# A vision-transformer layer: the first two patch tiles and the embedding weights loaded in thirds

**Trace summary.** The page is one execution under the profiler, slowest core; times in us unless marked ns, Lnnn a source line. Parts: engine busy times, 40 slices in busy tenths (PEclk is TensorE's granted clock), DMA queues, the critical chain, the costliest instruction groups (busy, mean ns, idle before and its releaser), DMA issues.

```text
span 182.3 us, 4150 instructions
## 1 busy us (share of the span) xinstructions
PE 172.9 (95%) x1525; PEld 157.6 (86%) x1525; DVE 119.6 (66%) x280; ACT 109.9 (60%) x379; POOL 86.3 (47%) x81
## 2 busy tenths in 40 slices
PE   7999999999999999999999999989999999999960
PEld 2799877999988888887989899879899999999960
DVE  0856674891358777789856789889648665665620
ACT  3166793365586766668949343785855865766600
POOL 1058979695032333346541054204508458298633
PEclk9999999999999999999999999999999999999998
DMA  5999956746700000029310069999039999222212
GB/s 161 376 410 412 368 158 168 187 93 210 252 4 0 0 4 0 5 36 390 101 75 36 0 185 296 353 384 302 2 66 387 268 311 374 49 22 25 22 22 22
DMA packets 17601, 29.78 MB, mean 163 GB/s; under 512 B 1730, under 2 KB 13186, under 8 KB 17489
## 3 DMA queue, kind: packets, MB, share of 16 engines
q1 hardware_dynamic: 16270, 27.82, 46.2%
q0 software_dynamic: 896, 0.79, 3.5%
q10 hardware_dynamic: 416, 0.92, 1.5%
HBM read 25.70 MB, written 1.39 MB: 149 GB/s over the span
## 4 chain that ended last, share of the span: by engine, by line
PE 68%; DVE 10%; ACT 9%; DMA 5%; issue 3%; SPq 1%; POOLq 1%; POOL 1%; DVEq 0%; ACTq 0%
PE bank L1326 16%; PE bank L1070 12%; PE bank L1342 11%; PE bank L1172 8%; ACT e_sb L532 6%; PE bank L1044 5%; PE bank L1152 4%; DMA patches_sb<-patches 4%; PE bank L1135 3%; PE bank L1211 3%; PE bank L1123 2%; DMA out<-y_sb,row_at 2%; DVE ln_sb L670 1%; DVE neg_max L726 1%; DVE eT_sb L736 1%
## 5 line engine op out<-in xcount | busy, mean ns | idle before, releaser
L532 ACT ACTIVATE e_sb<-bank,neg_max 111x111 f32<-111x111 f32 (+1 forms) x96 | 31.7, 360 | 12.5 <-DVE neg_max L726 12.5
L385 POOL TENSOR_TENSOR e_sb<-e_sb,row_inv 111x444 f32<-111x444 f32 (+1 forms) x24 | 20.1, 844 | 34.9 <-DVE row_inv L745 34.9
L1326 PE MATMUL bank<-xe_sb,w 128*128 128x93 f32 x256 | 29.7, 275 | 0.4 <-DVE xe_sb L916 0.4
L1326 PEld LDWEIGHTS bank<-xe_sb,w 128*128 128x128 f32 x256 | 29.1, 192 | 0.8 <-issue 0.7
L417 POOL TENSOR_TENSOR w_lo<-w,w_hi 128x1024 fp32r<-128x1024 f32 x8 | 21.6, 2702 | 9.8 <-ACT w_hi L595 9.8
L427 POOL DMA_INDIRECT out<-y_sb,row_at x8 | 12.9, 1606 | 20.9 <-DMA out<-y_sb,row_at 11.2
L595 ACT ACTIVATE w_hi<-w 128x1024 fp32r<-128x1024 f32 x16 | 16.1, 1051 | 9.9 <-PE bank L1342 9.9
L532 ACT ACTIVATION_READ_ACCUMULATOR e_sb<-bank,neg_max 111x1 f32 (+1 forms) x96 | 21.4, 223 | 0.0
L1070 PE MATMUL bank<-lnT_hi,w_hi 128*128 128x296 f32 x64 | 20.7, 324 | 0.2 <-DVE kT_sb L759 0.2
L633 ACT ACTIVATE bank<-bank,b_sb 128x93 f32<-128x93 f32 x64 | 15.8, 316 | 6.1 <-PE bank L1326 6.1
L1070 PE MATMUL bank<-lnT_hi,wqk_lo 128*128 128x296 f32 x64 | 19.1, 299 | 0.0
(11 more groups left out here) (153 smaller groups left out, 433.9 us busy)
## 6 DMA issues: line engine op xcount, KB each, us to landing
w<-w SPq DMA_DIRECT2D x16, 1024.0 KB, 7.4
patches_sb<-patches SPq DMA_DIRECT2D x3, 384.0 KB, 6.6
w_raw<-wv SPq DMA_DIRECT2D x1, 1024.0 KB, 9.3
w_raw<-wq SPq DMA_DIRECT2D x1, 1024.0 KB, 12.0
w_raw<-wk SPq DMA_DIRECT2D x1, 1024.0 KB, 15.1
wo_sb<-wo SPq DMA_DIRECT2D x1, 1024.0 KB, 17.5
wT_sb<-wT ACTq DMA_DIRECT2D x2, 384.0 KB, 5.0
patches_sb<-patches SPq DMA_DIRECT2D x4, 192.0 KB, 5.5
```

Source lines behind the costliest of these rows:

```text
L385: pool.tensor_tensor(e, e, row_inv[0:n, g % 2, b, :].unsqueeze(2).to_broadcast([n, 4, n]), ALU.mult).then_inc(norm_ready, 1)
L532: act.activation(e_sb[0:n, g % 2, b, j, 0:n], score_bank(g, b)[0:n, j * W3:j * W3 + n], ACT.Exp, bias=neg_max[0:n, g % 2, b, j:j + 1], acc ...
L1326: last = mm(bank[UP_BANKS[q]][:, k * CAP:(k + 1) * CAP], w1_sb[e][:, c, hc * 128:(hc + 1) * 128], xe_sb[:, c, e, :], start=c == 0, stop=c ...
```

**Starting point.**

- median of 3 runs: 184.14 us (183.93 to 184.62)
- time of the profiled execution: 184.11 us
- its span: 182.3 us
- PE busy: 172.9 us (95%)
- DVE, ACT, POOL busy: 119.6, 109.9, 86.3 us
- share of the chain that ended last: PE 68%, DVE 10%, ACT 9%, DMA 5%
- waits of the first 24 us: PEld (L990) for patches: 1.0 us, 2 times
- DVE split_lo (L694) for ACT split_hi (L479): 1.2 us, once

**Task.**

```python
def tok(x, W, b, class_token, pos_embedding):
    patches = _patchify(x)                                # (16, 36, 768)
    proj = jnp.einsum('bnk,dk->bnd', patches, W) + b      # (16, 36, 256)
    cls = jnp.broadcast_to(class_token, (B, 1, 256))
    return jnp.concatenate([cls, proj], axis=1) + pos_embedding

h = tok(x, ...)
h = h + attn(layernorm(h), Wq, bq, Wk, bk, Wv, bv, Wo, bo)   # 16 heads of 64
h = h + ffn(layernorm(h), router, w1, b1, w2, b2)            # 8 experts, top 2, capacity 93
```

**Change tried.** Patches of the first two tiles are laid out in memory so that a third (two of the six chunks, of both tiles) is one contiguous stretch of each partition, and one DMA loads it; the embedding weights come in thirds too. TensorE multiplies third by third, both tiles in each. The third tile's high part is cast in two instructions of three chunks each, and TensorE may begin when the first is done; the low part waits for both. The constants other than the identity are loaded behind the key weights instead of ahead of the value weights. Eight matmuls on zeros run at the start instead of ten.

```diff
-WARM_UP = 10
+WARM_UP = 8
...
+        THIRDS = [slice(i * PC // 3, (i + 1) * PC // 3) for i in range(3)]
+
+        def third(tiles, i):
+            rows = SPLIT * PC // 3
+            return tiles[:, 0:SPLIT, :, :].rearrange("p t c n -> p (t c) n")[:, i * rows:(i + 1) * rows, :]
...
         @block.sync
         def _(sp):
-            for i in range(2):
-                cs = slice(i * PC // 2, (i + 1) * PC // 2)
-                for t in range(SPLIT):
-                    sp.dma_start(patches_sb[:, t, cs, :], patches[:, t, cs, :]).then_inc(half_in[t][i], 16)
+            for i in range(3):
+                sp.dma_start(third(patches_sb, i), third(patches, i)).then_inc(third_in[i], 16)
             for t in range(SPLIT, NT):
                 sp.dma_start(patches_sb[:, t, :, :], patches[:, t, :, :]).then_inc(patches_in[t], 16)
                 if t == SPLIT:
                     sp.dma_start(const_sb[:, 0:C_TRI], consts[:, 0:C_TRI]).then_inc(ident_in, 16)
-            sp.dma_start(const_sb[:, C_TRI:C_END], consts[:, C_TRI:C_END]).then_inc(const_in, 16)
             for i, w in ((2, wv), (0, wq), (1, wk)):
...
+            sp.dma_start(const_sb[:, C_TRI:C_END], consts[:, C_TRI:C_END]).then_inc(const_in, 16)
...
         @block.scalar
-            for i in range(2):
-                cs = slice(i * PC // 2, (i + 1) * PC // 2)
+            for i, cs in enumerate(THIRDS):
                 act.dma_start(wT_sb[:, cs, :], wT[:, cs, :]).then_inc(wT_in[i], 16)
...
-            high_patches(2)
+            act.wait_ge(patches_in[SPLIT], 16)
+            act.activation(split_hi[:, 0, 0:PC // 2, :], patches_sb[:, SPLIT, 0:PC // 2, :], ACT.Copy).then_inc(split_hi0_ready, 1)
+            act.activation(split_hi[:, 0, PC // 2:PC, :], patches_sb[:, SPLIT, PC // 2:PC, :], ACT.Copy).then_inc(split_hi_ready, 1)
...
         @block.vector
-            for i in range(2):
-                cs = slice(i * PC // 2, (i + 1) * PC // 2)
+            for i, cs in enumerate(THIRDS):
                 dve.wait_ge(wT_in[i], 16)
                 dve.tensor_copy(wT_hi[:, cs, :], wT_sb[:, cs, :]).then_inc(wT_hi_ready, 1)
...
+            dve.wait_ge(split_hi0_ready, 1)
             dve.wait_ge(split_hi_ready, 1)
             dve.tensor_tensor(split_lo[:, 0, :, :], patches_sb[:, SPLIT, :, :], split_hi[:, 0, :, :].bitcast(f32),
...
         @block.tensor
+            def embed_third(t, i):
...
+                pe.wait_ge(third_in[i], 16)
+                pe.wait_ge(wT_in[i], 16)
+                each = PC // 3
+                for k in range(each):
+                    mm(dst, third(patches_sb, i)[:, t * each + k, 0:n], wT_sb[:, i * each + k, :], start=i == 0 and k == 0,
+                       stop=False)
...
             def embed(t):
...
-                pe.wait_ge(split_hi_ready, t - SPLIT + 1)
-                pe.wait_ge(wT_lo_ready, 2)
+                pe.wait_ge(wT_lo_ready, 3)
...
                 for c in range(PC):
+                    if t == SPLIT and c == 0:
+                        pe.wait_ge(split_hi0_ready, 1)
+                    elif c == (PC // 2 if t == SPLIT else 0):
+                        pe.wait_ge(split_hi_ready, t - SPLIT + 1)
...
-            for half in range(2):
+            for i in range(3):
                 for t in range(SPLIT):
-                    embed_half(t, half)
+                    embed_third(t, i)
```

More of the change, by code:

```diff
@@ L192, in build @@
             "const_in ident_in emb_in bv_in bqk_in wo_in bo_in router_in b1_in b2_in")
-        wT_in = [sem(f"wT_in{i}") for i in range(2)]
-        half_in = [[sem(f"half_in{t}_{i}") for i in range(2)] for t in range(SPLIT)]
+        THIRDS = [slice(i * PC // 3, (i + 1) * PC // 3) for i in range(3)]
+        def third(tiles, i):
+            rows = SPLIT * PC // 3
+            return tiles[:, 0:SPLIT, :, :].rearrange("p t c n -> p (t c) n")[:, i * rows:(i + 1) * rows, :]
+        wT_in = [sem(f"wT_in{i}") for i in range(3)]
+        third_in = [sem(f"third_in{i}") for i in range(3)]
+        split_hi0_ready = sem("split_hi0_ready")
         emb_hi_ready, emb_ready, sel_ready, sqrt_table, exp_table = sems("emb_hi_ready emb_ready sel_ready sqrt_table exp_table")
@@ L982, in _ @@
             mm = pe.matmul
-            def embed_half(t, half):
+            def embed_third(t, i):
                 n = TILES[t][1]
                 dst = bank[EMBED_BANKS[t]][0:n, 0:D]
[L987 to L990, removed]
+                pe.wait_ge(third_in[i], 16)
[4 more added lines that the diff above has]
+                       stop=False)
             def embed(t):
@@ L1404 @@
         emb[first_row:first_row + EMB_ROWS, D:] = sel
+    patches = padded.reshape(PC, 128, NT, 128).transpose(1, 2, 0, 3).copy()
+    thirds = patches[:, 0:SPLIT].reshape(128, SPLIT, 3, PC // 3, 128).transpose(0, 2, 1, 3, 4)
+    patches[:, 0:SPLIT] = thirds.reshape(128, SPLIT, PC, 128)
     arrays = {
-        "patches": padded.reshape(PC, 128, NT, 128).transpose(1, 2, 0, 3),
+        "patches": patches,
         "wT": np.asarray(L0_tok_W).T.reshape(PC, 128, D).transpose(1, 0, 2),
```

**After the run.** The edit hardly moved the run time (+0.27%).

The changed kernel takes 184.69 us (median of 20 runs, 184.32 to 186.01), the kernel before beside it 184.36 us (20 runs, 183.86 to 184.76). The ratio is 1.0027, 95% interval 1.0016 to 1.0039. The medians lie 0.33 us apart; the ratio and its interval stand for a loss of 0.3 to 0.7 us. The profiled execution took 184.62 us with a span of 182.8 us; before it was 184.11 us and 182.3 us.

A forecast was written before the change was run, and what follows sets the result against it. It took the kernel's head to be bound by the patches' arrival and, behind them, a chain through ScalarE and VectorE. Terms summed to 184.14 - 0.25, about 183.9 us, range 183.1 to 184.6 us.

The forecast's parts named there:

- within 0.5%: Whole kernel: time within 0.5% of the kernel before, chance 0.79; faster by over 0.5% had 0.14, slower 0.07.
- the chain's gain: Third patch tile's landing through cast, low part, statistics and normalisation: 0.1 to 0.3 us, what counts at TensorE's 23.34 us wait.
- the bytes ahead of the third tile stay the same: Loads at the head: DMA engines full; larger packets and one issue fewer may bring the third tile 0.2 to 0.4 us earlier.
- TensorE sooner: Embedding: matmuls start about 0.5 us earlier, the third tile's 0.7 to 0.9 us earlier at best; little reaches the end.
- Two casts, and the constants: Third tile's cast in two costs about 0.1 us more than one; constants move behind loads that nothing waited for.
- The strongest way to slower: Embedding: with two warm-ups fewer the clock falls to half, 24 matmuls up to 4.6 us longer, partly hidden; about 187 us.

**Why the prediction was wrong.**

The prediction was 183.9 us, a gain of 0.25 us, with "within 0.5%" the likeliest; measured were 184.69 against 184.36 us, a loss of 0.27% by the ratio of the runs. The time stayed within 0.5%, but it moved the other way and lies just above the forecast range of 183.1 to 184.6 us.

**The main cause.** With larger packets of patches, smaller ones of weights and one weight load more, the queue that carries the embedding weights and, last, the embedding constants fell behind: 0.50 MB from 3 to 6 us where it had been 0.72. The constants landed at 9.15 us instead of 8.0. ScalarE makes the selection rows from them before it casts the third tile, so that cast started at 9.88 us instead of 9.28, although the tile was there at 8.9. VectorE's low part, the first statistics and the chain of normalisations carried the delay on: TensorE's last wait for VectorE ahead of the rest of the value projection ended at 24.00 us instead of 23.34, and the span was 0.5 us longer. With nothing changed but the order on ScalarE, the casts ahead of the selection rows, the kernel took 184.07 us, 0.9994 of the kernel before: the loss was gone. The same order in the kernel before, where the constants came in time, changed nothing (1.0003).

**The step that failed.** The prediction let the chain begin with the third tile's landing and put the chain's gain at 0.1 to 0.3 us. That landing did come sooner, by some 0.3 us, inside the 0.2 to 0.4 us that were forecast. But the cast had a second condition, ScalarE's own order, with a slack of 0.56 us in the trace before (the idle time ahead of the cast). The prediction summed the bytes of all queues ("the bytes ahead of the third tile stay the same") and did not ask how two queues share full engines. What one queue gained, the other lost: more than 1.1 us at its end, twice the slack. How much of that comes from the packets and how much from the later issue (the constants were issued at 2.14 us instead of 1.66) is not parted cleanly: in the kernel before, larger packets of patches alone made the constants 0.8 us late, and in the changed kernel with packets of 1 KB they were still 0.5 us late.

**TensorE sooner.** Forecast were 0.5 us at the first full-precision matmul; 0.27 us were measured. TensorE nevertheless came to the last additions for the first two tiles later than before (10.55 instead of 10.33 us), as its first matmuls ran at half pace (the slowest 767 ns instead of 379), and it began the third tile's matmuls at 10.97 us instead of 10.76, where 0.7 to 0.9 us sooner had been held possible. Neither set the time: TensorE's additions had ended at 11.13 us, and VectorE's first statistics began at 11.69, right behind the third tile's low part. With ten warm-ups again the kernel took 184.75 us (1.0024), so the shorter warm-up is not the loss.

**Two casts, and the constants.** The cost of two casts was put at 0.1 us; from the first cast's start to the low part's start it went from 0.87 to 0.93 us. The constants behind the key weights landed near 22.0 us (issued at 6.39, 15.6 us to landing), and their first use at 23.9 us did not wait, as forecast.

**The strongest way to slower**, the clock at half over the whole embedding for about 187 us, is not what happened to the median: the granted clock read 1.00, the half pace of the matmuls ended near 6 us, and the 24 of them took 5.93 us instead of 5.45. With weights in halves and eight warm-ups six of twelve runs took 186.2 to 186.8 us, and none with ten; no trace of such a run was taken.

**What the load side did not give back.** If a late queue is the source, a change of loads should win the time back, and none did. With the constants issued ahead of the last third of the weights, that third landed at 9.1 us and held VectorE (1.0028). With the weights in halves and ten warm-ups TensorE waited for the second half (1.0033). With the patches in packets of 1 KB the queue moved 0.59 MB and the constants came at 8.5 us, but the third tile landed at 9.3 us, later than in the changed kernel; the traced execution won part of the time back, the median did not (1.0025), which is not explained. In the other direction the kernel before, given only larger packets of patches, had its constants at 8.8 us instead of 8.0 and took 1.0018; in its trace the first statistics waited for TensorE at half pace, so that this loss came from the constants is not shown. So the order on ScalarE is shown as the way by which the late constants cost the time; that they come late through the sharing of the engines is well supported by the traces, with the later issue as a second part; that the loss can be undone by loads alone is not shown.

The Trainium skill says in "DMA: Bandwidth & Descriptors", section "Queues, rings and completion order", that each DMA engine goes round between the queues that have work, a packet at a time. A packet there is a bundle of descriptors, typically some 9 to 17, and need not be what the profile counts as a packet (here 1 to 3 KB each), so the counts do not test that rule. By the profile's packets the two queues moved near-equal numbers from 3 to 6 us, 274 against 291 before and 278 against 332 after, so that the bytes followed the packets' sizes roughly; with patches in packets of 1 KB it was 320 against 523, not one to one.

**What to carry to other kernels.**

Here, with the DMA engines full (share 1.05), loads made larger or earlier in one queue came with a later landing of what stood last in the other. Before changing a load, read the landing of every load of the same microseconds and the slack of whatever waits for it. An engine that works in order turns that landing into a delay of work whose own data are there; the idle time ahead of an instruction, and what ended it, is the slack to compare with. Put work whose data come last behind work whose data are there, if it is not needed sooner. And read more than one execution: the same loads landed up to 0.5 us apart in three traces, as much as the whole loss.

**What the runs showed of the hardware that was not expected.**

TensorE's matmuls on zeros took 634 ns each at first and 379 ns later, while the granted clock read 1.00 (the 2.4 GHz level) in every stretch read. The change of pace came near 4 us in the traced execution of the kernel before, and after 6 us in that of the changed kernel with ten warm-ups, which had been on the same matmuls since 1.19 us. It differs between executions with the same ten warm-ups: these took 3.64 us in the kernel before and 3.74 us in the changed kernel with weights in halves, but 4.45 us, all at the slow pace, in three other traces (the changed kernel with ten warm-ups, the kernel before with larger packets, and the kernel before with only ScalarE's order changed). So a slow first matmul in one trace is no proof that a change made it slow; what sets the time was not tried.
